# A two-layer decoder in one program: the minimum of the quantised sigmoid on ScalarE instead of VectorE

## The chip, the cores and the metric

One core of a Trainium2 chip runs the whole program. The time is the device time of one execution, in microseconds (us). Of several executions the median is given.

## The reference, cut to what matters

The model is a decoder of two layers on x of 16 x 256 x 256 (float32) with a context of 16 x 77 x 256. Five of its six blocks (a state-space block, a cross attention, a ternary feed-forward, a causal attention, a perceiver attention) come ahead of the block that the change touches, the quantised feed-forward of the second layer:

```python
def act_qdq(x):
    qmax = 2.0 ** (ACT_BITS - 1) - 1.0
    scale = jnp.maximum(jnp.max(jnp.abs(x)) / qmax, 1e-12)
    return jnp.clip(jnp.round(x / scale), -qmax - 1.0, qmax) * scale

def fixed_qdq_u16(x):
    scale = 1.0 / 65536.0
    return jnp.clip(jnp.round(x / scale), 0.0, 65535.0) * scale

x = act_qdq(x)
up = act_qdq(x @ lpbq_dequant(w_up).T)
gate = act_qdq(x @ lpbq_dequant(w_gate).T)
sig = fixed_qdq_u16(jax.nn.sigmoid(gate))
gate = act_qdq(gate * sig)
o = act_qdq(gate * up)
return o @ lpbq_dequant(w_down).T
```

Each `act_qdq` needs the largest absolute value over the whole tensor before a single element of its result can be made. So the block falls into stages with a barrier between them.

## The kernel before, in words

The first five blocks and the dequantising of the last block's weights are "strands" whose steps a planner interleaves on the engines; they take the first 3390 us or so. The change leaves them alone, but for one constant set at the start. The last block follows in an order written out by hand, in `quantised_steps`: each step has an engine, and every engine runs its own steps in the order of that list.

All 16 x 256 rows lie in SBUF at once, transposed: `big` holds the gate, 128 partitions x 6 chunks x 4096 columns of float32. The work is cut into NP = 8 pieces of 512 columns, so one piece is 128 x 3072 elements. Two buffers of a piece's size, `tmp[0]` (which lies in the tile `stage`) and `tmp[1]` (the tile `tmp`), take turns.

The stages, each ended by `scale(n)` (a small maximum on VectorE "mx", a maximum over the partitions on GpSimd "all", and on VectorE "inv", which makes the scale and its inverse):

1. Gate stage ("pj", "pjx", "pjm"): the gate is multiplied out and its largest absolute value is found. It ends with `scale(1)`.
2. Sigmoid stage, the one that the change touches. For each piece p, in the order of the list: on ScalarE "gr" (the gate divided by its scale, plus a constant RNE = 12582912 that rounds to whole numbers, in place, L1767), on GpSimd "gq" (minus RNE, times the scale, L1816), on TensorE "um" (three pairs of chunks of the up projection, into two PSUM banks each, L1678, only to find their largest value) and on VectorE "umx" (that maximum, L1724, three for a piece). One place later in the list, for piece p - 1: on ScalarE "sr" (the sigmoid into `tmp[p % 2]`, L1787, and its rounding times 65536 plus RNE, L1767 by the helper `rounded`), on VectorE "sx": subtract RNE and take the minimum with 65535 (L1730), multiply by 2^-16 and by the gate (L1732), and reduce the product to its largest absolute value (L1734). ScalarE therefore runs gr 0, gr 1, sr 0, gr 2, sr 1, ... gr 7, sr 6, sr 7, and VectorE umx 0, umx 1, sx 0, umx 2, sx 1, ... umx 7, sx 6, sx 7. "sr" of piece p waits for the multiplication ("si") of piece p - 2, which frees its buffer. Behind sx 7 come `scale(2)` and `scale(3)`.
3. Up stage ("rr", "pq", "up", "ur", "px"): the up projection is multiplied out again, this time to be rounded, and multiplied by the rounded gate. ScalarE's "rr" needs `scale(3)`; "ur" (L1800) empties the PSUM banks of "up" and stands behind "rr" on ScalarE. "px" on VectorE is L1739, L1742 and L1744. The 8 banks let TensorE run four pairs ahead, and no further until the first "ur" has run.
4. Down stage ("or", "oq", "dn", "lna" to "lnc", "final"): rounding, the last matmuls (L1687), and the layer norm of each batch.

The program text of a step is in `vector_quantised`, `scalar_quantised` and `gpsimd_quantised`. `F.done` and `F.inc` are the marks (semaphore counts) by which a step waits for another; a wait stands even between two steps of one engine where the second reads what the first wrote.

Of the kernel before, what the change touches and what calls it, by code (L numbers as in the profile page):

```python
# [10 lines left out]
ALU = mybir.AluOpType  # L11
ACT = mybir.ActivationFunctionType
# [4 lines left out]
P = 128  # L17
BANK = 512
NEG = -1e30
RNE = 12582912.0  # L20
EXP_LN = "natural_log_exp_and_others"

PE, DVE, SCALAR, POOL, SYNC = "tensor", "vector", "scalar", "gpsimd", "sync"
# [169 lines left out]
class Steps:  # L193
# [5 lines left out]
    def add(self, t, name, engine, cost, after=(), inner=(), psum=None):  # L199
        self.steps.append(Step(t, name, engine, cost, tuple(after), tuple(inner) + (name,) if engine != SYNC else (), psum))  # L200
# [223 lines left out]
def quantised_steps(B, NP, NF1):  # L424

    steps = []

    def add(name, engine, *inner):
        steps.append(Step(len(steps), name, engine, 0, (), (*inner, name) if engine != SYNC and name != ("table",) else (), None))

    def scale(n):
        add(("mx", n), DVE)
        add(("all", n), POOL)
        add(("inv", n), DVE, ("sc", n))

    def rows(p):
        add(("xr", p), SCALAR)
        add(("xq", p), DVE)

    def gate(p):  # L440
        for i in range(NF1):
            add(("pj", p, i), PE)
            add(("pjx", p, i), SCALAR)
            add(("pjm", p, i), DVE)

    def product(p):
        add(("or", p), SCALAR)
        add(("oq", p), DVE)

    scale(0)  # L450
    rows(0)
    rows(1)
    for p in range(NP):
        gate(p)
        if p + 2 < NP:
            rows(p + 2)
    scale(1)
    for p in range(NP + 1):
        if p < NP:
            add(("gr", p), SCALAR)  # L460
            add(("gq", p), POOL)
            for i in range(0, NF1, 2):
                add(("um", p, i), PE)
                add(("umx", p, i), DVE)
        if p > 0:
            add(("sr", p - 1), SCALAR, ("sg", p - 1))
            add(("sx", p - 1), DVE, ("sm", p - 1), ("si", p - 1))
    scale(2)
    scale(3)
    for p in range(NP):  # L470
        add(("rr", p), SCALAR)
        add(("pq", p), POOL)
        for i in range(0, NF1, 2):
            add(("up", p, i), PE)
            add(("ur", p, i), SCALAR)
        add(("px", p), DVE, ("uq", p), ("pr", p))
    scale(4)
    add(("table",), SCALAR)
    product(0)
    add(("row", 0), SYNC)  # L480
    add(("row", 1), SYNC)
    for b in range(B):
        if b % 2 == 0 and b // 2 + 1 < NP:
            product(b // 2 + 1)
        if b + 2 < B:
            add(("row", b + 2), SYNC)
        add(("dn", b), PE)
        add(("lna", b), DVE, ("dr", b), ("st", b), ("ag", b))
        add(("lnb", b), POOL)
        add(("lnc", b), DVE)  # L490
        add(("final", b), SYNC)
    return steps
# [13 lines left out]
def decoder_kernel(nc, I, out):  # L506
    B, T, D = I["x"].shape
    S2 = I["ctx"].shape[1]
    NT, ND = T // P, D // P
# [21 lines left out]
    W_MAX, A_MAX = 7.0, 32767.0  # L531
# [4 lines left out]
    ctx = ExitStack()  # L536
    with ctx:
# [13 lines left out]
        F = Strand(semaphore, "quantised", quantised_steps(B, NP, NF1), 1)  # L551
# [19 lines left out]
        def sb(scope, name, shape, dt=F32):  # L571
            return scope.enter_context(nc.sbuf_tensor(name, shape, dt))
# [9 lines left out]
        wq_dram = {n: dram(n + "_scaled", (P, ND, E)) for n in ("a_wq", "p_wq")}  # L582

        ident = sb(ctx, "ident", [P, P])
        constants = sb(ctx, "constants", [P, 1 + NT])
        rne, half = constants[:, 0:1], constants[:, 1:]
        amax5 = sb(ctx, "amax5", [P, B])

        def norm_tiles(scope, name, n):
# [1103 lines left out]
        def vector_quantised(e, g, s):  # L1693
            k = s[0]
            if k == "mx":
                n = s[1]
# [6 lines left out]
            elif k == "inv":  # L1703
                n = s[1]
                v = scales[:, n, :]
                g.wait_ge(*F.done(0, ("all", n)))
                e.tensor_scalar(v[:, 2:3], v[:, 1:2], 1.0 / A_MAX, 1e-12, ALU.mult, ALU.max).then_inc(*F.inc(0, ("sc", n)))
                g.wait_ge(*F.done(0, ("sc", n)))
                e.reciprocal(v[:, 3:4], v[:, 2:3]).then_inc(*F.inc(0, s))
            elif k == "xq":  # L1710
                p = s[1]
                g.wait_ge(*F.done(0, ("xr", p)))
# [13 lines left out]
            elif k == "sx":  # L1726
                p = s[1]
                gp = piece(big, p)
                g.wait_ge(*F.done(0, ("sr", p)))
                e.tensor_scalar(tmp[p % 2], tmp[p % 2], RNE, 65535.0, ALU.subtract, ALU.min).then_inc(*F.inc(0, ("sm", p)))  # L1730
                g.wait_ge(*F.done(0, ("sm", p)))
                e.scalar_tensor_tensor(gp, tmp[p % 2], 2.0 ** -16, gp, ALU.mult, ALU.mult).then_inc(*F.inc(0, ("si", p)))  # L1732
                g.wait_ge(*F.done(0, ("si", p)))
                e.tensor_reduce(part[:, 2, p:p + 1], gp, AX.XY, ALU.max, apply_absolute_value=True).then_inc(*F.inc(0, s))  # L1734
            elif k == "px":
# [27 lines left out]
        def scalar_quantised(e, g, s):  # L1763
            k = s[0]

            def rounded(a, inverse, mark):
                e.activation(a, a, ACT.Identity, bias=rne[:], scale=inverse).then_inc(*F.inc(0, mark))  # L1767
# [13 lines left out]
            elif k == "sr":  # L1781
# [4 lines left out]
                    g.wait_ge(*F.done(0, ("si", p - 2)))  # L1786
                e.activation(sl, piece(big, p), ACT.Sigmoid).then_inc(*F.inc(0, ("sg", p)))  # L1787
                g.wait_ge(*F.done(0, ("sg", p)))
                rounded(sl, 65536.0, s)
            elif k == "rr":  # L1790
                g.wait_ge(*F.done(0, ("inv", 3)))
                rounded(piece(big, s[1]), scale(3)[1], s)
# [50 lines left out]
        def _(e):  # L1843
            g = Gate(e)
            e.memset(ident[:], 0.0).then_inc(*SD.inc(0, "ident0"))
            e.memset(rne[:], RNE).then_inc(*SD.inc(0, "rne"))
            e.memset(half[:], -0.5).then_inc(*SD.inc(0, "half"))
            e.memset(causal[:], 0.0).then_inc(*SD.inc(0, "causal0"))
# [200 lines left out]
```

## Time and profile before

| | us |
|---|---|
| median of 3 runs | 3782.62 |
| lowest, highest | 3781.0, 3789.3 |
| the profiled execution | 3778.74 |
| its span in the trace | 3776.9 |

Busy time by engine, from the page (PE is TensorE's matmuls, PEld its weight loads, DVE VectorE, ACT ScalarE, POOL GpSimd):

```profile
PE 3242.3 (86%) x19044; PEld 2376.1 (63%) x19044; DVE 2586.3 (68%) x3719; ACT 2241.7 (59%) x5102; POOL 1840.2 (49%) x1937
PE banks L964 11%; PE banks L1079 6%; PE banks L1437 4%; PE banks L1447 4%; PE banks L1414 4%; PE banks L1426 4%; PE banks L1410 3%; POOL x_attn L1561 3%; PE banks L1408 3%; PE banks L1678 3%; PE banks L1082 3%; PE banks L1095 2%; PE banks L1117 2%; DMA cross_w<-w_ternary 2%; PE banks L780 2%
```

The first line is busy time, its share of the span and the number of instructions. The second is the chain of work that ended last, by line. Both are averages over the whole program, most of which is the strands. The sigmoid stage is about the stretch from 3479 to 3591 us of the span, the up stage from there to 3685, the down stage the rest.

In a timeline a row is: start, duration, engine, line, operation, result<-operands with their shapes, number of instructions, and in brackets the idle time before it and what ended it. A group of instructions has: line, engine, operation, result<-operands, shapes, number | busy us, mean ns | idle us before and what ended it. In a table of windows a row is: the stretch, its length, then busy us and number of instructions of each engine in the order above, the granted TensorE clock as a share of full speed (1.00 is 2.4 GHz, 0.50 is 1.2 GHz), the share of the DMA engines and GB/s.

### The profile page before, as it was taken

What the parts mean: (1) busy time and instruction counts of PE and PEld (TensorE: products, weight loads), DVE (VectorE), ACT (ScalarE), POOL (GpSimd) and SP (SyncE); (2) the same over time, 40 slices, a digit from 0 to 9 for tenths busy, and PEclk for the clock granted to TensorE, in tenths of its full rate; (3) what the DMA queues carried; (4) which work ended last, traced back from release to release, by engine and by line L of the source; (5) the groups of instructions that cost most, each with busy time, mean ns of one, the idle gap of its engine ahead of it and who ended that gap; (6) DMA issues with size and microseconds to landing.
All of it is one profiled execution on the core that took longest, in us unless ns stands there. A gap on an engine that the chain in (4) does not pass through costs nothing.

```text
span 3776.9 us, 51863 instructions
## 1 busy us (share of the span) xinstructions
PE 3242.3 (86%) x19044; PEld 2376.1 (63%) x19044; DVE 2586.3 (68%) x3719; ACT 2241.7 (59%) x5102; POOL 1840.2 (49%) x1937
## 2 busy tenths in 40 slices
PE   3167899999999999999999999999998989769879
PEld 2145667676767676767676767676776666544337
DVE  4777767686868777768686868686866642214985
ACT  4245666666666666666666666666665645324652
POOL 1556564646464646464646565656564622110321
PEclk8578999999999999999999999999999999879989
DMA  4011212121222222222222212222222221210002
GB/s 124 3 55 52 64 50 78 54 77 55 74 58 74 58 74 58 74 58 71 61 70 62 71 57 70 62 67 65 67 64 65 71 70 51 89 34 0 1 0 81
DMA packets 304301, 225.87 MB, mean 60 GB/s; under 512 B 25856, under 2 KB 298144, under 8 KB 299440
## 3 DMA queue, kind: packets, MB, share of 16 engines
q1 hardware_dynamic: 304048, 222.55, 19.3%
q8 instruction: 152, 2.49, 0.3%
q14 instruction: 101, 0.83, 0.1%
HBM read 209.90 MB, written 12.58 MB: 59 GB/s over the span
## 4 chain that ended last, share of the span: by engine, by line
PE 64%; DVE 12%; POOL 10%; ACT 6%; issue 3%; DMA 3%; SPq 1%; POOLq 0%; DVEq 0%; ACTq 0%
PE banks L964 11%; PE banks L1079 6%; PE banks L1437 4%; PE banks L1447 4%; PE banks L1414 4%; PE banks L1426 4%; PE banks L1410 3%; POOL x_attn L1561 3%; PE banks L1408 3%; PE banks L1678 3%; PE banks L1082 3%; PE banks L1095 2%; PE banks L1117 2%; DMA cross_w<-w_ternary 2%; PE banks L780 2%
## 5 line engine op out<-in xcount | busy, mean ns | idle before, releaser
L1561 POOL TENSOR_SCALAR x_attn<-x_attn,x_stat 128x333 f32<-128x333 f32 x512 | 380.0, 755 | 542.3 <-DVE x_stat L1488 542.2
L920 DVE TENSOR_TENSOR_SCAN states<-decay,states 128x1024 f32<-128x1024 f32 x256 | 591.5, 2332 | 0.0
L934 ACT ACTIVATE decay<-dtT,a_neg 128x255 f32<-128x255 f32 x1024 | 439.6, 499 | 114.8 <-DVE states L920 114.2
L949 POOL TENSOR_TENSOR y_sum<-y_sum,states 128x512 f32<-128x512 f32 x256 | 328.6, 1283 | 129.8 <-DVE states L924 129.6
L914 DVE TENSOR_TENSOR states<-uT,banks 128x1024 f32<-128x1024 f32 x256 | 309.1, 1212 | 113.5 <-POOL y_sum L951 104.3
L1542 ACT ACTIVATE x_attn<-banks 128x768 f32<-128x768 f32 x256 | 207.2, 809 | 239.7 <-PE banks L1437 238.8
L951 POOL TENSOR_TENSOR y_sum<-y_sum,states 128x512 f32<-128x512 f32 x256 | 328.5, 1283 | 20.1
L1484 DVE TENSOR_REDUCE x_stat<-banks 128x2 f32<-128x666 f32 x256 | 215.7, 843 | 175.2 <-PE banks L1429 173.8
L1354 POOL TENSOR_SCALAR a_attn<-a_attn,a_stat 128x128 f32<-128x128 f32 (+1 forms) x512 | 258.5, 523 | 146.3 <-DVE a_stat L1217 146.3
L924 DVE TENSOR_TENSOR states<-states,banks 128x1024 f32<-128x1024 f32 x256 | 304.6, 1202 | 0.0
L1437 PE MATMUL banks<-ident,x_attn 128*128 128x128 f32 x1536 | 222.1, 282 | 89.1 <-POOL x_attn L1561 60.4
L1534 ACT ACTIVATE x_attn<-banks,x_stat 128x333 f32<-128x333 f32 x512 | 269.9, 538 | 1.8 <-DVE x_stat L1484 1.7
L1212 DVE TENSOR_REDUCE a_stat<-banks 128x2 f32<-128x256 f32 (+1 forms) x256 | 130.7, 552 | 198.8 <-PE banks L1098 198.7
L1437 PEld LDWEIGHTS banks<-ident,x_attn 128*128 128x128 f32 x1536 | 173.1, 143 | 136.2 <-POOL x_attn L1561 110.8
L1079 PE MATMUL banks<-x3T,a_weight 128*128 128x256 f32 x1024 | 256.6, 394 | 1.0 <-issue 0.7
L1447 PE MATMUL banks<-x_attn,x_pair 128*64 128x256 f32 x1536 | 209.5, 411 | 42.0 <-ACT x_attn L1542 37.2
L1426 PE MATMUL banks<-x_pair 64*128 64x333 f32 x1024 | 213.3, 493 | 26.0 <-ACT x_pair L1526 15.8
L1310 ACT ACTIVATE a_attn<-banks,a_stat 128x128 f32<-128x128 f32 (+1 forms) x512 | 208.4, 426 | 34.5 <-DVE a_stat L1212 34.5
L1525 ACT ACTIVATE x_pair<-banks 128x845 f32<-128x845 f32 x128 | 112.3, 877 | 193.1 <-PE banks L1414 192.9
L1079 PEld LDWEIGHTS banks<-x3T,a_weight 128*128 128x128 f32 x1024 | 188.0, 194 | 41.5 <-issue 20.1
L1338 POOL TENSOR_TENSOR c_attn<-c_attn,l_stat 128x1232 f32<-128x1232 f32 x64 | 170.6, 2667 | 85.1 <-DVE l_stat L1182 65.5
L1302 ACT ACTIVATE a_pair<-banks 128x768 f32<-128x768 f32 x128 | 103.7, 811 | 180.5 <-PE banks L1082 180.5
(247 smaller groups left out, 7406.4 us busy)
## 6 DMA issues: line engine op xcount, KB each, us to landing
cross_w<-w_ternary SPq DMA_DIRECT2D x32, 1024.0 KB, 4.9
a_weight<-a_wq_scaled SPq DMA_DIRECT2D x128, 128.0 KB, 2.5
a_weight<-a_wk SPq DMA_DIRECT2D x128, 128.0 KB, 2.5
a_weight<-a_wv SPq DMA_DIRECT2D x128, 128.0 KB, 2.4
x_weight<-p_wq_scaled SPq DMA_DIRECT2D x128, 128.0 KB, 2.5
x_weight<-p_wk SPq DMA_DIRECT2D x128, 128.0 KB, 2.5
x_weight<-p_wv SPq DMA_DIRECT2D x128, 128.0 KB, 2.3
wo<-a_wo SPq DMA_DIRECT2D x16, 1024.0 KB, 5.7
```

Source lines behind the costliest of these rows:

```text
L914: e.tensor_tensor(state[i], uT[b % 2][:, 2 * i:2 * i + 2, :].unsqueeze(2).to_broadcast([P, 2, 2, T]), each("B"), ALU.mult).then_inc(*S.inc ...
L920: e.tensor_tensor_scan(f, d, f, 0.0, ALU.mult, ALU.add).then_inc(*S.inc(b, s))
L924: e.tensor_tensor(state[i], state[i], each("C"), ALU.mult).then_inc(*S.inc(b, s))
L934: m = e.activation(decay[c // 2][:, c % 2, q, 1:T], dtT[b % 2][:, c, 1:T], ACT.Exp, scale=a_neg[:, c, 2 * n + q:2 * n + q + 1])
L949: e.tensor_tensor(part_of, part_of, state[i][:, :, 0, :], ALU.add).then_inc(*S.inc(b, ("acc", n, i, 0)))
L951: e.tensor_tensor(part_of, part_of, state[i][:, :, 1, :], ALU.add).then_inc(*S.inc(b, s))
L964: m = e.matmul(bank[:, t * D:(t + 1) * D], lhs[:, c, t * P:(t + 1) * P], w[:, c, :], start=c == 0, stop=c == n - 1)
L1079: e.matmul(bank[:, i * T:(i + 1) * T], w[:, i, c, :], x3T[:, c, :], start=c == 0, stop=c == ND - 1)
L1426: e.matmul(both[:, j, 0:KEYS], sl[o:o + HD, t * P:(t + 1) * P], sl[o:o + HD, x_k0:x_k0 + KEYS], start=True, stop=False)
L1437: m = e.transpose(both[:, j, i * P:(i + 1) * P], x_probs[v % 2][:, j, i * P:(i + 1) * P], ident[:])
L1447: m = e.matmul(bank[o:o + HD, :], sl[:, at + o:at + o + HD], x_probsT[p % 2][:, j, i * T:(i + 1) * T], start=i == 0, stop=i == NK - 1)
L1561: m = e.tensor_scalar(pr, pr, stat[:, 2, j:j + 1], 1.0, ALU.mult, ALU.mult)
```

## The change

The order of `quantised_steps` stays. In "sr", ScalarE runs a third pass behind the rounding: Relu of (RNE + 65535) - x, with a new constant `top` as its bias and -1 as its scale, in place. With x = RNE + n, n being the rounded sigmoid, this is max(0, 65535 - n) = 65535 - min(n, 65535). In "sx", VectorE no longer runs L1730; the multiplication takes (that value - 65535) times the gate, which is -min(n, 65535) times the gate. The product is now 65536 times as large and has the opposite sign. The absolute maximum goes into scale 3, which is made with the factor 2^-16; the inverse of scale 3 is multiplied by -2^-16 in one more small operation on VectorE. What "rr" and "pq" make of the product is then what it was.

```diff
-        add(("inv", n), DVE, ("sc", n))
+        add(("inv", n), DVE, ("sc", n), *([("rc", n)] if n == 3 else []))
...
-            add(("sr", p - 1), SCALAR, ("sg", p - 1))
-            add(("sx", p - 1), DVE, ("sm", p - 1), ("si", p - 1))
+            add(("sr", p - 1), SCALAR, ("sg", p - 1), ("sn", p - 1))
+            add(("sx", p - 1), DVE, ("si", p - 1))
...
-        constants = sb(ctx, "constants", [P, 1 + NT])
-        rne, half = constants[:, 0:1], constants[:, 1:]
+        constants = sb(ctx, "constants", [P, 2 + NT])
+        rne, half, top = constants[:, 0:1], constants[:, 1:1 + NT], constants[:, 1 + NT:]
...
+                if n == 3:
+                    e.tensor_scalar(v[:, 2:3], v[:, 1:2], 2.0 ** -16 / A_MAX, 1e-12, ALU.mult, ALU.max).then_inc(*F.inc(0, ("sc", n)))
+                    g.wait_ge(*F.done(0, ("sc", n)))
+                    e.reciprocal(v[:, 3:4], v[:, 2:3]).then_inc(*F.inc(0, ("rc", n)))
+                    g.wait_ge(*F.done(0, ("rc", n)))
+                    e.tensor_scalar(v[:, 3:4], v[:, 3:4], -2.0 ** -16, None, ALU.mult).then_inc(*F.inc(0, s))
...
-                e.tensor_scalar(tmp[p % 2], tmp[p % 2], RNE, 65535.0, ALU.subtract, ALU.min).then_inc(*F.inc(0, ("sm", p)))
-                g.wait_ge(*F.done(0, ("sm", p)))
-                e.scalar_tensor_tensor(gp, tmp[p % 2], 2.0 ** -16, gp, ALU.mult, ALU.mult).then_inc(*F.inc(0, ("si", p)))
+                e.scalar_tensor_tensor(gp, tmp[p % 2], 65535.0, gp, ALU.subtract, ALU.mult).then_inc(*F.inc(0, ("si", p)))
...
-                rounded(sl, 65536.0, s)
+                rounded(sl, 65536.0, ("sn", p))
+                g.wait_ge(*F.done(0, ("sn", p)))
+                e.activation(sl, sl, ACT.Relu, bias=top, scale=-1.0).then_inc(*F.inc(0, s))
...
+            e.memset(top, RNE + 65535.0)
```

## Rows read from the trace of the kernel before

**Rows 1.** Busy time by stretches, a window in the sigmoid stage.

```profile
3500.00:3550.00 50.00, 46.81 (x109) 20.17 (x108) 49.72 (x25) 40.04 (x15) 21.39 (x5) 1.00 0.00 0
```

**Rows 2.** The chain that ended last: start, us, what; end of the stage.

```profile
3498.03 1.22 DVE part L1724
...
3585.78 3.35 DVE part L1734
...
3589.23 0.13 issue
...
3590.66 0.16 DVE scales L1707
...
3591.05 2.95 ACT big L1767
```

**Rows 3.** Groups by line and form, VectorE, 3498 to 3589.1 us.

```profile
L1734 DVE TENSOR_REDUCE part<-big 128x1 f32<-128x3072 f32 x8 | 26.8, 3353 | 0.3
L1724 DVE TENSOR_REDUCE part<-banks 128x1 f32<-128x1024 f32 x19 | 22.1, 1214 | 2.2 <-PE banks L1678 2.2
...
L1730 DVE TENSOR_SCALAR tmp<-tmp 128x3072 f32<-128x3072 f32 x4 | 7.0, 1750 | 0.0
```

**Rows 4.** Timeline of VectorE in the sigmoid stage.

```profile
3499.18 3.69 DVE L1730 TENSOR_SCALAR stage<-stage 128x3072 f32<-128x3072 f32 x1
...
3526.58 3.36 DVE L1732 SCALAR_TENSOR_TENSOR big<-stage,big 128x3072 f32<-128x3072 f32 x1
...
3538.42 3.36 DVE L1732 SCALAR_TENSOR_TENSOR big<-tmp,big 128x3072 f32<-128x3072 f32 x1
...
3580.60 1.75 DVE L1730 TENSOR_SCALAR tmp<-tmp 128x3072 f32<-128x3072 f32 x1
3582.39 3.36 DVE L1732 SCALAR_TENSOR_TENSOR big<-tmp,big 128x3072 f32<-128x3072 f32 x1
```

**Rows 5.** Groups by line and form, ScalarE, 3480 to 3590 us.

```profile
L1767 ACT ACTIVATE big<-big,constants,scales 128x3072 f32<-128x3072 f32 x8 | 23.4, 2934 | 1.8 <-DVE scales L1709 1.8
...
L1787 ACT ACTIVATE stage<-big 128x3072 f32<-128x3072 f32 x4 | 11.0, 2761 | 9.6 <-DVE big L1732 6.7 <-POOL big L1816 2.9
L1787 ACT ACTIVATE tmp<-big 128x3072 f32<-128x3072 f32 x4 | 11.0, 2760 | 12.6 <-DVE big L1732 12.6
L1787 ACT ACT_TABLE_LOAD x1 | 1.3, 1283 | 0.0
```

**Rows 6.** Timeline of ScalarE, from the first sigmoid on.

```profile
3489.84 2.77 ACT L1787 ACTIVATE stage<-big 128x3072 f32<-128x3072 f32 x1 [2.90 <-POOL big L1816]
3492.64 2.85 ACT L1767 ACTIVATE stage<-stage,constants 128x3072 f32<-128x3072 f32 x1
3495.41 2.93 ACT L1767 ACTIVATE big<-big,constants,scales 128x3072 f32<-128x3072 f32 x1
3498.24 2.75 ACT L1787 ACTIVATE tmp<-big 128x3072 f32<-128x3072 f32 x1
```

**Rows 7.** Timeline of GpSimd in the sigmoid stage.

```profile
3498.43 2.82 POOL L1816 TENSOR_SCALAR big<-big,scales 128x3072 f32<-128x3072 f32 x1 [5.81 <-ACT big L1767]
...
3526.78 5.85 POOL L1816 TENSOR_SCALAR big<-big,scales 128x3072 f32<-128x3072 f32 x1 [5.98 <-ACT big L1767]
```

**Rows 8.** Timeline of TensorE, end of the sigmoid stage and the up stage.

```profile
3570.03 10.57 PE L1678 MATMUL banks<-xqT,upT 128*128 128x512 f32 x24 [1.27 <-DVE part L1724]
3595.14 70.42 PE L1678 MATMUL banks<-xqT,upT 128*128 128x512 f32 x160 [14.54 <-ACT stage L1800]
```

**Rows 9.** Timeline of VectorE at the program's start.

```profile
0.94 0.06 DVE L1847 MEMSET constants<- 128x2 f32 x1
```

**Rows 10.** Windows: PE and PEld alone in the first row, all in the second.

```profile
3598.00:3599.00 1.00, 1.00 (x4) 0.51 (x3) 0.91 0.00 0
...
3689.00:3691.00 2.00, 2.00 (x7) 1.63 (x7) 0.00 (x0) 2.00 (x1) 0.00 (x0) 0.67 0.00 0
```

More of the change, by code:

```diff
@@ L1706, in vector_quantised @@
                 g.wait_ge(*F.done(0, ("all", n)))
-                e.tensor_scalar(v[:, 2:3], v[:, 1:2], 1.0 / A_MAX, 1e-12, ALU.mult, ALU.max).then_inc(*F.inc(0, ("sc", n)))
-                g.wait_ge(*F.done(0, ("sc", n)))
-                e.reciprocal(v[:, 3:4], v[:, 2:3]).then_inc(*F.inc(0, s))
+                if n == 3:
[4 more added lines that the diff above has]
+                    e.tensor_scalar(v[:, 3:4], v[:, 3:4], -2.0 ** -16, None, ALU.mult).then_inc(*F.inc(0, s))
+                else:
+                    e.tensor_scalar(v[:, 2:3], v[:, 1:2], 1.0 / A_MAX, 1e-12, ALU.mult, ALU.max).then_inc(*F.inc(0, ("sc", n)))
+                    g.wait_ge(*F.done(0, ("sc", n)))
+                    e.reciprocal(v[:, 3:4], v[:, 2:3]).then_inc(*F.inc(0, s))
             elif k == "xq":
```

## The prediction, as put on record before the result was known

> **What bounds the kernel now.** I read the page first, then the busy time by stretches, the chain of waits from 3400 us on, the groups of VectorE and ScalarE in the stretch of the changed steps, and the timelines of the engines there. The change touches steps that run once, in the last 380 us, so only a stretch of some 100 us of the 3776.9 us span is in play. In the windows VectorE is busy 49.7 of 50 us from 3500 to 3550, where ScalarE has 40.0 and GpSimd 21.4 [rows 1]. The chain of waits says the same: from 3498.03 until 3589.13 it goes through VectorE alone, and then hands over: the maximum of the last piece, GpSimd's reduction over partitions, two small operations, and ScalarE's first rounding of the next stage at 3591.05 [rows 2]. So what ends this stage is the last reduction of L1734, and everything later (the up stage, 3591 to 3685, and the down stage to the end) hangs on it by a fixed distance.
>
> In that stage VectorE does for each of 8 pieces: three reductions of PSUM (3 x 1.21 us less a little overlap), the subtract-and-minimum (1.75 us where alone), the multiplication (3.36) and the reduction of the product (3.35) [rows 3]. From one piece's multiplication at 3526.58 to the next one's at 3538.42 is 11.84 us [rows 4]. ScalarE does gate rounding, sigmoid and sigmoid rounding, and then waits 3.35 us each period for a free buffer (12.6 us in 3 waits for `tmp`, 6.7 in 2 for `stage`) [rows 5]: VectorE is late and ScalarE is ahead.
>
> **VectorE's side of the change.** The subtract-and-minimum L1730 goes in each of 8 pieces. From its start to the start of the multiplication behind it is 1.79 us (3580.60 to 3582.39) [rows 4]. The first took 3.69 us (3499.18), 1.94 longer than the others, while GpSimd's operation of 3498.43 was running on the same tile `big`; start to start 3.72. So VectorE loses 3.72 + 7 x 1.78 = 16.2 us of work. The multiplication keeps its form (one scalar and two tensors, 128x3072), so it keeps 3.36 us; a subtraction in the place of the first multiplication I cost at nothing, between -0.1 and +0.1 us for a piece, since the reduction of this size too, a quite different operation, takes 3.35 [rows 3]. Its period would be 11.84 - 1.78 = 10.06 us.
>
> **ScalarE's side.** A third full-size pass goes into each piece. The trace of before has no Relu. Nearest rows: sigmoid 2.76 us (no pointer operand), rounding with a pointer for the bias 2.85, gate rounding with two pointers 2.93, all 128x3072 [rows 5, 6]. Relu has a pointer bias and a constant scale, the rounding's form: 2.85. Bounds 2.76 and 2.93. It waits for the rounding before it, as the rounding waits for the sigmoid: 2.80 us from start to start for a sigmoid of 2.77 (3489.84 to 3492.64), so 0.03 of wait. Without a wait the next one starts 2.77 after the start of a 2.85 one (3492.64 to 3495.41), and 2.83 after a 2.93 one [rows 6]. The new period of ScalarE is then
>
> gate rounding 2.83 + sigmoid 2.79 + rounding, now waited for, 2.88 + Relu 2.77 = 11.27 us.
>
> That is more than VectorE's 10.06: the bound moves from VectorE at 11.84 to ScalarE at 11.27. Does anything stop ScalarE from running through? Its wait for the buffer (the multiplication two pieces back) ends some 10 us before it is asked (the multiplication is done 3.4 us after the Relu of its piece, the next sigmoid into that buffer comes 2.83 + 8.44 + 2.83 us after that Relu). GpSimd's scaling of the gate: it takes 2.82 us where it gets on, 5.85 when it starts beside the multiplication (3526.78, the multiplication having begun at 3526.58) [rows 7]. In the new order a gate rounding of 2.93 starts as a multiplication starts (the one stands behind the same Relu for which the other waits), so GpSimd asks 2.95 us into the 3.36 and loses 0.4; its result is needed more than 8 us later. TensorE produces a piece in 24 matmuls, some 10.3 us when it runs through (70.42 us for the 160 from 3595.14 on, with a slow start) [rows 8], and is not the bound either: it only sets when the third PSUM reduction of a piece can run, which is up to 1 us before the multiplication.
>
> **The sum.** ScalarE's first sigmoid starts at 3489.84 [rows 6], before the change as after it. The sigmoid of piece 6 then starts at 3489.84 + 6 x 11.27 = 3557.4. Piece 7 has no gate rounding ahead of it (that order stays): its sigmoid starts 2.79 + 2.88 + 2.77 = 8.44 later, at 3565.9, and its Relu ends 2.79 + 2.88 + 2.85 = 8.52 after that, at 3574.4. VectorE is free by then (piece 6 is ready at 3566.0 and takes 3.39 + 3.35 = 6.74, to 3572.7). The last product and reduction end at 3574.4 + 6.74 + 0.03 = 3581.2, against 3585.78 + 3.35 = 3589.13 now [rows 2]. Gain 8.0 us. So of 16.2 us that VectorE sheds, half is given back: ScalarE comes up as the bound, and the last piece now goes through one more pass of 2.9 us where it lost one of 1.8.
>
> Scale 3 gets one more small operation on VectorE, on the path between the stages: 0.16 us as its neighbour of the same form at 3590.66, with 0.02 behind it [rows 2]: -0.18. The new constant is one MEMSET of 0.06 us on VectorE at the start, where VectorE then waits from 5 to 31 us for a transfer [rows 9]: nothing; if that cover were gone, 0.02 us, as these overlap. Gain 7.8 us.
>
> The up stage: 4 groups of matmuls are done ahead, then TensorE sits idle from 3580.6 to 3595.14 until the first bank is freed, its granted clock falls to 0.50 (1.2 GHz) and, at 0.91 in the microsecond from 3598, is back at 2.4 GHz at about 3598.2 [rows 8, 10]. After the change TensorE has no gaps in the stage, its last group ends near 3573.7 and it restarts near 3587.4: 13.7 us idle instead of 14.5. The clock falls all the same. The restart at 3685.15 took until about 3690.3 (0.67 from 3689 to 3691) [rows 10], 5.2 us against 3.1; if the new restart falls like that one, 2.1 us more run at half speed and about 1.1 us of the gain go. I take 0, bounds -1.1 and +1.5 (no slow stretch at all).
>
> Against the profiled execution, 3778.74 us, that makes 3770.9. The median of the runs shown is 3.9 us higher, 3782.62, with runs from 3781.0 to 3789.3. The timed runs are what the result is read from, so the forecast is 3782.62 - 7.8 = 3774.8 us.
>
> **Weighed against a rule.** In the rows, minimum and subtraction for 3072 columns cost VectorE 1.75 us, and no pass of ScalarE at this size costs under 2.76 [rows 3, 5]. The Trainium skill's page "ScalarE: Activation LUTs", section "Rules for kernel authors", says that relu and min belong on VectorE rather than on ScalarE. The trace agrees in the prices, and taken as a verdict the rule would have the kernel no faster, which is rival (b)'s result. I follow the waits instead: ScalarE has 3.35 us spare in a period of 11.84 and is asked for 2.88 [rows 5].
>
> **The rivals.**
> (a) VectorE stays the bound and the full 16.2 us come off: 3778.74 - 16.0 = 3762.7, or 3766.6 on the median. For that Relu would have to take ScalarE under 1.6 us; no row of this size is under 2.76. Chance 0.04.
> (b) Same mechanism, but most of the gain under the limit of measurement (0.2% of 3780 is 7.6 us, about what a measurement of this kernel can tell from no change). The margin is 0.2 us: 0.03 us more for each Relu, or the longer slow restart of 1.1 us, bring it under. Relu at 2.93 takes 8 x 0.07 = 0.6, both together leave 6.1; a wait before Relu like the 0.13 seen around GpSimd's reduction [rows 2] would take another 0.8 and leave 5.3. Time 3777.3 on the median. For it: three small terms that can hardly go the other way but for the clock. Chance 0.15 for a gain of 3 to 6.5.
> (c) Slower: Relu is not among the functions that are loaded with the sigmoid, so ScalarE reloads before Relu and again before the next sigmoid. One load is 1.28 us, and the stage has just one, at its start, though sigmoid and rounding alternate [rows 5]. The period would be 11.27 + 2 x 1.28 = 13.83, piece 6's sigmoid at 3572.8, piece 7's at 3572.8 + 8.44 + 2.57 = 3583.8, its Relu's end 8.52 + 1.28 later at 3593.6, the stage's end at 3600.4, 11.3 later than now and with the 0.18 a loss of 11.5: 3790.2, or 3794.1 on the median. It decides as soon as a load costs over 0.5 us. For it: no Relu is seen anywhere in the trace; against: Identity runs behind the sigmoid without a load. Chance 0.05.
> The Trainium skill's page "ScalarE: Activation LUTs", section "Table sets: the hidden batching unit", has relu in every set, which speaks against (c). By the same page a switch of set costs 1.38 us of draining beside the load, and 15 switches would then take some 20 us more.
>
> **How the numbers follow.** The forecast has 0.76, with gains from 6.5 to 9.5; I give two thirds of it, 0.50, to over 0.2%, and 0.26 to within. With (a) faster is 0.54. Within 0.2% gets 0.26 + 0.13 of (b) = 0.39. Slower gets 0.05 of (c) and 0.02 of (b) with the runs' own spread of some us: 0.07. The range: 3771.0 from a gain of 9.5 and a run or two at the low edge, down to 3769.5; above, (b)'s 5.3 gives 3777.3, and 3 us for where the median of a few runs falls, 3780.5. Left out are (a), (c) and the ends of the spread.
>
> **What would show it.** In the changed kernel ScalarE should run without idle from the first sigmoid to the last Relu, 30 passes in all with a period near 11.27, with one table load; VectorE should idle about 1.2 us a period before the multiplication, released by Relu; the multiplication should stay at 3.36 and GpSimd's scaling fall from 5.85 to about 3.2. The first rounding of the next stage should start near 3583.3 instead of 3591.05. The forecast is wrong if ScalarE idles, if Relu is not 2.85, if a load stands between the passes, or if what is won by 3583 is lost again in the up stage, whose length (3591.05 to the restart at 3685.15) should stay 94.1 us.

## The result

| | before | changed |
|---|---|---|
| median of 15 runs, us | 3781.0 | 3772.7 |
| lowest, highest | 3775.48, 3789.73 | 3768.57, 3783.16 |
| ratio of the runs to those of the kernel before | | 0.9978, 95% interval 0.9969 to 0.9987 |
| the profiled execution | 3778.74 | 3775.4 |

The changed kernel is 0.22% faster, 8.3 us of 3781.0, with an interval of 0.13% to 0.31%. The forecast was 3774.8 us and a gain of 7.8. Of the 2.1 us between the forecast and the median, 1.6 are the kernel before's own, whose median went from 3782.62 in 3 runs to 3781.0 in 15.

The profile of the changed kernel shows the new bound. A window in the sigmoid stage, columns as in [rows 1]:

```profile
3500.00:3550.00 50.00, 50.00 (x118) 22.23 (x117) 44.85 (x22) 49.74 (x19) 14.68 (x5) 1.00 0.00 0
```

VectorE has gone from 49.72 to 44.85 of 50 us, ScalarE from 40.04 to 49.74, and TensorE, at 50.00 instead of 46.81, has no gap in this window any more. ScalarE's timeline, answering to [rows 6]:

```profile
3493.12 2.77 ACT L1793 ACTIVATE stage<-big 128x3072 f32<-128x3072 f32 x1 [2.27 <-POOL big L1824]
3495.93 2.85 ACT L1773 ACTIVATE stage<-stage,constants 128x3072 f32<-128x3072 f32 x1
3498.81 2.85 ACT L1797 ACTIVATE stage<-stage,constants 128x3072 f32<-128x3072 f32 x1
3501.57 2.94 ACT L1773 ACTIVATE big<-big,constants,scales 128x3072 f32<-128x3072 f32 x1
3504.41 2.75 ACT L1793 ACTIVATE tmp<-big 128x3072 f32<-128x3072 f32 x1
...
3574.87 2.86 ACT L1797 ACTIVATE tmp<-tmp,constants 128x3072 f32<-128x3072 f32 x1
3586.61 2.95 ACT L1773 ACTIVATE big<-big,constants,scales 128x3072 f32<-128x3072 f32 x1 [8.88 <-DVE scales L1713]
```

L1797 is Relu: 2.85 us, 2.76 to the start of the next pass. No row between the first sigmoid and the last Relu has an idle time in brackets. VectorE's multiplication, with what it waits for, and GpSimd's scaling, answering to [rows 4] and [rows 7]:

```profile
3503.09 3.35 DVE L1738 SCALAR_TENSOR_TENSOR big<-stage,big 128x3072 f32<-128x3072 f32 x1
...
3546.79 3.36 DVE L1738 SCALAR_TENSOR_TENSOR big<-stage,big 128x3072 f32<-128x3072 f32 x1 [1.13 <-ACT stage L1797]
...
3558.05 3.36 DVE L1738 SCALAR_TENSOR_TENSOR big<-tmp,big 128x3072 f32<-128x3072 f32 x1 [1.13 <-ACT tmp L1797]
...
3577.76 3.36 DVE L1738 SCALAR_TENSOR_TENSOR big<-tmp,big 128x3072 f32<-128x3072 f32 x1 [1.69 <-ACT tmp L1797]
```

```profile
3504.61 4.52 POOL L1824 TENSOR_SCALAR big<-big,scales 128x3072 f32<-128x3072 f32 x1 [8.71 <-ACT big L1773]
...
3527.15 3.15 POOL L1824 TENSOR_SCALAR big<-big,scales 128x3072 f32<-128x3072 f32 x1 [7.72 <-ACT big L1773]
```

From 3546.79 to 3558.05 is 11.26 us: the period has gone from 11.84 to 11.26, and VectorE now waits 1.13 us in it for Relu. One group and one restart complete it: a single table load in the stage, answering to [rows 5], and TensorE's restart, answering to [rows 8]:

```profile
L1793 ACT ACT_TABLE_LOAD x1 | 1.3, 1283 | 0.0
```

```profile
3590.70 71.14 PE L1678 MATMUL banks<-xqT,upT 128*128 128x512 f32 x160 [13.26 <-ACT stage L1808]
```

**Where the time went.** The end of the program cut at four starts: the first gate rounding, the first sigmoid, the first rounding of the up stage, the first matmul of the down stage.

| us | before | changed | difference |
|---|---|---|---|
| from the span's start to the first gate rounding | 3479.86 | 3483.77 | +3.91 |
| to the first sigmoid | 9.98 | 9.35 | -0.63 |
| to the first rounding of the up stage | 101.21 | 93.49 | -7.72 |
| up stage | 94.10 | 94.82 | +0.72 |
| down stage | 91.75 | 92.17 | +0.42 |
| span | 3776.9 | 3773.6 | -3.3 |

The 3.91 us arise in the strands, which the change leaves alone but for the constant; an experiment below takes up whether the new constant does it. Behind the first gate rounding the changed kernel is 7.21 us shorter. In the experiments I give the length of the sigmoid stage from the first gate rounding to the first rounding of the up stage: 111.19 before, 102.84 changed.

### The profile page after: what moved, and what is told of

Read it like the earlier page. It is cut to its first block, busy times and chain, and to the rows that moved or that the text cites. A ratio compares the mean times of both kernels' runs of the same rounds, so it can differ in the third digit from the quotient of the medians.

```text
span 3773.6 us, 51865 instructions
## 1 busy us (share of the span) xinstructions
PE 3244.6 (86%) x19044; PEld 2378.5 (63%) x19044; DVE 2571.8 (68%) x3713; ACT 2263.7 (60%) x5110; POOL 1831.9 (49%) x1937
## 4 chain that ended last, share of the span: by engine, by line
PE 62%; POOL 10%; DVE 10%; ACT 8%; issue 6%; DMA 3%; SPq 1%; POOLq 0%; DVEq 0%; ACTq 0%
PE banks L964 11%; PE banks L1079 6%; PE banks L1437 4%; PE banks L1447 4%; PE banks L1414 4%; PE banks L1426 4%; PE banks L1410 3%; POOL x_attn L1561 3%; PE banks L1408 3%; PE banks L1082 3%; PE banks L1117 2%; PE banks L1095 2%; DMA cross_w<-w_ternary 2%; PE banks L780 2%; PE banks L1687 2%
```

## The experiments

All ratios are to the kernel before, run on the same chip.

**1. Is ScalarE's pace the bound?** Three kernels change the work of one engine each. Leaving out Relu, and with it the minimum:

```diff
-                e.scalar_tensor_tensor(gp, tmp[p % 2], 65535.0, gp, ALU.subtract, ALU.mult).then_inc(*F.inc(0, ("si", p)))
+                e.scalar_tensor_tensor(gp, tmp[p % 2], RNE, gp, ALU.subtract, ALU.mult).then_inc(*F.inc(0, ("si", p)))
...
-                rounded(sl, 65536.0, ("sn", p))
-                g.wait_ge(*F.done(0, ("sn", p)))
-                e.activation(sl, sl, ACT.Relu, bias=top, scale=-1.0).then_inc(*F.inc(0, s))
+                rounded(sl, 65536.0, s)
```

The factor on the inverse of scale 3 is 2^-16 here instead of -2^-16, as the product keeps its sign.

> The changed kernel without the Relu pass; the minimum with 65535 is left out of the computation. The stage is measured from the start of the first gate rounding to the start of the first rounding of the up stage: 111.2 us in the kernel before, 102.8 in the changed one. Theory A (the changed stage runs at ScalarE's pace, 11.27 us a piece, and then through one last product and reduction): ScalarE falls to 8.4 a piece, VectorE (10.06) and TensorE (10.3) become the bound, and the stage is 96.5 us, 6.3 shorter than in the changed kernel. Rival B (the gain came from VectorE and GpSimd no longer hindering each other, 5.85 to 3.15 us, and the sum of VectorE's work is what counts): VectorE's work is as in the changed kernel, so the stage stays at 102.8.

Stage 96.62 us, ratio 0.9961 (0.9945 to 0.9976). Theory A had 96.5. From the second to the seventh VectorE's multiplications now start 10.0 to 10.3 us apart. Rival B, for which nothing should have moved, falls.

Relu and a further pass of VectorE:

```diff
+                e.tensor_scalar(tmp[p % 2], tmp[p % 2], 0.0, 65535.0, ALU.subtract, ALU.min).then_inc(*F.inc(0, ("sm", p)))
+                g.wait_ge(*F.done(0, ("sm", p)))
                 e.scalar_tensor_tensor(gp, tmp[p % 2], 65535.0, gp, ALU.subtract, ALU.mult).then_inc(*F.inc(0, ("si", p)))
```

> The changed kernel with Relu on ScalarE and, behind it, a further pass of VectorE of the removed one's form and size (minus 0, minimum with 65535, which changes nothing). Theory A: VectorE at 11.84 a piece is the bound again and ScalarE's third pass hides in its slack: the stage is 109.3 us, 6.5 longer than in the changed kernel and 1.9 shorter than before, since the first such pass no longer meets GpSimd's operation. If it still meets it, 111.2. Rival C (a third pass on ScalarE always costs its 2.9 us a piece): 111.2 + 23 = 134 us.

Stage 112.98 us, ratio 1.0007 (0.9997 to 1.0017). Rival C's 134 is out: the third pass of ScalarE does hide behind a slower VectorE. But the stage is 3.7 us more than the 109.3 of theory A, and VectorE's timeline in this kernel says where:

```profile
3505.92 3.36 DVE L1740 SCALAR_TENSOR_TENSOR big<-stage,big 128x3072 f32<-128x3072 f32 x1
...
3517.76 5.86 DVE L1740 SCALAR_TENSOR_TENSOR big<-tmp,big 128x3072 f32<-128x3072 f32 x1
...
3530.32 2.77 DVE L1738 TENSOR_SCALAR stage<-stage 128x3072 f32<-128x3072 f32 x1
```

while GpSimd's in the same kernel has

```profile
3517.39 3.03 POOL L1826 TENSOR_SCALAR big<-big,scales 128x3072 f32<-128x3072 f32 x1 [5.42 <-ACT big L1775]
3528.66 2.82 POOL L1826 TENSOR_SCALAR big<-big,scales 128x3072 f32<-128x3072 f32 x1 [8.24 <-ACT big L1775]
```

A scaling that begins 0.37 us ahead of the multiplication goes with 5.86 - 3.36 = 2.5 us more for it, another with 1.0 more for the extra pass (2.77 instead of 1.75): together 3.5 of the 3.7. The prediction had looked only at the other direction, GpSimd held up by VectorE.

A second Relu:

```diff
-                e.activation(sl, sl, ACT.Relu, bias=top, scale=-1.0).then_inc(*F.inc(0, s))
+                e.activation(sl, sl, ACT.Relu, bias=top, scale=-1.0).then_inc(*F.inc(0, ("sn2", p)))
+                g.wait_ge(*F.done(0, ("sn2", p)))
+                e.activation(sl, sl, ACT.Relu, bias=zero, scale=1.0).then_inc(*F.inc(0, s))
```

(`zero` is one more constant.)

> The changed kernel with a second Relu (of a value that is 0 or more, so it changes nothing) behind the first. Theory A: each piece takes ScalarE 2.88 us more, 14.15, nothing hides it: the stage is 102.8 + 8 x 2.88 = 125.9 us, and the whole 23 us or 0.61% slower than the changed kernel. Rival B (VectorE's work and its port decide): 102.8, no change, or a few us where ScalarE's surplus shows at the end.

Stage 126.22 us, 23.4 longer; ratio 1.0035 (1.0021 to 1.0048), 0.57% over the changed kernel's. Eight passes of 2.88 are 23.0, so nothing of a further pass is hidden. The three kernels together show ScalarE as the bound: take its pass away and the stage loses 6.2 us, add one and every microsecond shows, slow VectorE down to 11.84 a piece and the pass hides.

**2. Does the new constant cost anything in the strands?**

```diff
-        constants = sb(ctx, "constants", [P, 1 + NT])
+        constants = sb(ctx, "constants", [P, 2 + NT])
...
+            e.memset(top, RNE + 65535.0)
```

> The kernel before with nothing but the new constant: the wider tile of constants and one more MEMSET. In the profile of the changed kernel the first gate rounding starts at 3483.8 us against 3479.9 before, 3.9 later, though the strands ahead of it are untouched. Theory: that is the spread of the executions; the ratio to the kernel before is 1.000 within its interval. Rival: the constant costs some us in the strands (another address or order): ratio 1.001 (3.9 of 3780), and the changed kernel's gain in the stage was larger than the time shows.

Ratio 1.0000 (0.9988 to 1.0011), stage 110.39 us. The first gate rounding of its profiled execution starts at 3483.51; in the other kernels' profiles it lies between 3476.46 and 3484.82, though the strands are the same in all. So a start that is 3.9 us later in one profile says nothing. The interval would not show a cost under 4 us for certain, but no sign of one is left.

**3. Sharing the passes out.** ScalarE late at 11.27 us and VectorE with 1.13 to spare suggest giving some pieces back:

```diff
+                if p in ON_VECTOR:      # (0, 5)
+                    e.tensor_scalar(tmp[p % 2], tmp[p % 2], RNE, 65535.0, ALU.subtract, ALU.min).then_inc(*F.inc(0, ("sm", p)))
+                    g.wait_ge(*F.done(0, ("sm", p)))
+                    e.scalar_tensor_tensor(gp, tmp[p % 2], -1.0, gp, ALU.mult, ALU.mult).then_inc(*F.inc(0, ("si", p)))
+                else:
...
+                if p in ON_VECTOR:
+                    rounded(sl, 65536.0, s)
+                else:
...
```

In each of the two places the code behind `else` is that of the changed kernel.

> The changed kernel, but pieces 0 and 5 without Relu: VectorE does their subtraction and minimum as in the kernel before, and multiplies by -1 and the gate. Theory A (per piece ScalarE 11.27 with Relu and 8.4 without; VectorE 10.06 without the minimum and 11.84 with it; whoever is late at the end decides): ScalarE is relieved of 5.8 us, VectorE takes on 3.6 us of its 1.1 us slack a piece, TensorE's 10.3 a piece comes close, and a hand-made schedule with these durations ends 4.2 us earlier: the stage (first gate rounding to first rounding of the up stage) 98.6 us against 102.8. If VectorE's pass meets GpSimd's operation, up to 2.5 of it are lost each time. Rival D (the moved bound is the last piece's tail alone): no gain, 102.8, since the last piece is as before.

Stage 103.40 us, ratio 0.9985 (0.9975 to 0.9995): no gain over the changed kernel, though for another reason than rival D's. Two multiplications of this kernel take 4.57 us; experiment 5 takes that up.

**4. The wait behind GpSimd's reduction.** In the changed kernel GpSimd's reduction ends at 3483.35 and its next operation starts at 3490.27, with data that was ready at 3486.7:

```profile
3483.00 0.35 POOL L1820 PARTITION_ALL_REDUCE scales<-scales  x1 [89.40 <-DVE scales L1702]
3490.27 5.63 POOL L1824 TENSOR_SCALAR big<-big,scales 128x3072 f32<-128x3072 f32 x2 [6.92 <-ACT big L1773]
```

(The second row is the scalings of pieces 0 and 1.) Moving piece 0's to VectorE:

```diff
-            add(("gq", p), POOL)
+            if p:
+                add(("gq", p), POOL)
             for i in range(0, NF1, 2):
                 add(("um", p, i), PE)
                 add(("umx", p, i), DVE)
+                if p == i == 0:
+                    add(("gq", 0), DVE)
...
+            elif k in ("gq", "pq"):
+                p, n = s[1], 1 if k == "gq" else 3
+                g.wait_ge(*F.done(0, ("gr" if n == 1 else "rr", p)))
+                e.tensor_scalar(piece(big, p), piece(big, p), RNE, scale(n)[0], ALU.subtract, ALU.mult).then_inc(*F.inc(0, s))
...
-                    if s.name == ("gq", 0):
+                    if s.name == ("gq", 1):
                         first_phase_over(g)
```

The last lines are GpSimd's waits for the end of all strands; they stand ahead of its first scaling, and so go to piece 1's. They are a rival for the delay in this stage: GpSimd's part of the gap could be these waits. The up stage has no such waits, and there the changed kernel's gap is 7.14 us.

> The changed kernel with the first piece's gate scaling on VectorE instead of GpSimd, behind its first PSUM maximum. In every profile GpSimd's first scaling starts 6.7 to 7.6 us after the end of its reduction over partitions (3483.35 to 3490.27 in the changed kernel), though its data is ready 3.5 us earlier. Theory E (GpSimd is held up for some 7 us behind that reduction, and the first sigmoid waits for it): the first sigmoid starts when ScalarE is through with two gate roundings and the table load, 7.1 us after the first gate rounding instead of 9.35; the stage is 100.6 us, 2.2 shorter. GpSimd's own first scaling, now piece 1's, still starts 6.7 us or more behind the reduction. Rival: the wait is in the data (gate rounding 0): then VectorE's operation starts as late and the stage stays at 102.8.

The first half holds: the first sigmoid starts 7.09 us after the first gate rounding, and GpSimd's first scaling, now piece 1's, 7.2 us behind the reduction. The second half fails: the stage is 103.15 us, ratio 0.9980 (0.9970 to 0.9990). The head start of 2.3 us got lost on the way. The end of the first Relu, and VectorE, in this kernel:

```profile
3493.28 2.85 ACT L1804 ACTIVATE stage<-stage,constants 128x3072 f32<-128x3072 f32 x1
```

```profile
3498.67 1.23 DVE L1739 TENSOR_REDUCE part<-banks 128x1 f32<-128x1024 f32 x1 [2.21 <-PE banks L1681]
3499.81 5.29 DVE L1745 SCALAR_TENSOR_TENSOR big<-stage,big 128x3072 f32<-128x3072 f32 x1
...
3511.80 4.57 DVE L1745 SCALAR_TENSOR_TENSOR big<-tmp,big 128x3072 f32<-128x3072 f32 x1
...
3523.07 4.58 DVE L1745 SCALAR_TENSOR_TENSOR big<-stage,big 128x3072 f32<-128x3072 f32 x1
```

and GpSimd:

```profile
3499.07 2.83 POOL L1831 TENSOR_SCALAR big<-big,scales 128x3072 f32<-128x3072 f32 x1 [8.99 <-ACT big L1780]
3510.34 2.83 POOL L1831 TENSOR_SCALAR big<-big,scales 128x3072 f32<-128x3072 f32 x1 [8.44 <-ACT big L1780]
3521.61 2.83 POOL L1831 TENSOR_SCALAR big<-big,scales 128x3072 f32<-128x3072 f32 x1 [8.45 <-ACT big L1780]
```

Read the two together. The scaling of 3510.34 ends at 3513.17, 1.4 us behind the start of the multiplication at 3511.80, which takes 4.57 instead of 3.36. With that, VectorE's period is 10.06 + 1.21 = 11.27, exactly ScalarE's, and it doesn't catch up: GpSimd's scalings come in ScalarE's rhythm, and each multiplication but the last two is stretched by what VectorE would have gained, 1.21 us, the first by 1.93. The Trainium skill's page "SBUF — State Buffer", section "SBUF: two separate sides", says that a VectorE operation with two SBUF inputs and a GpSimd operation that reads SBUF exclude each other, the later one being blocked until the earlier is through. The traces agree in both directions: 4.57 and 5.29 us for the multiplication here and 5.86 in the kernel with both passes, 5.85 for the scaling in [rows 7].

The same step in the up stage:

```diff
-        add(("pq", p), POOL)
+        add(("pq", p), POOL if p else DVE)
```

(VectorE's code for the scaling is the one above.)

> The changed kernel with the first piece's scaling in the up stage (step pq 0) on VectorE instead of GpSimd. In the changed kernel that operation starts at 3593.14, 7.1 us behind the reduction's end and 3.6 behind its data, and VectorE's first product at 3597.49. Theory E: VectorE's first product starts near 3594.7; VectorE gets ahead of GpSimd in each period, and the stage ends with the last rounding of ScalarE instead of 3.7 us behind it: from the first rounding of the stage to the first matmul of the down stage 91.0 us instead of 94.8 (94.1 before the change). Rival: VectorE stays locked to TensorE's pace of 10.3 us a piece in its present phase and the length stays within 0.5 us of 94.8.

Up stage 90.97 us, ratio 0.9972 (0.9961 to 0.9982); VectorE's first product starts at 3595.57 in this kernel's profile, 8.1 us after the first rounding of the stage instead of 10.9. Here the phase turns the right way: VectorE gets ahead of GpSimd's scalings, its first pass over "up" (L1745 in the changed kernel, L1749 here) falls from 3.60 us to 1.82, and now it is GpSimd that takes 5.01. First the changed kernel, then this one:

```profile
3615.35 3.60 DVE L1745 TENSOR_SCALAR stage<-stage,scales 128x3072 f32<-128x3072 f32 x1
```

```profile
3612.33 1.82 DVE L1749 TENSOR_SCALAR stage<-stage,scales 128x3072 f32<-128x3072 f32 x1 [1.51 <-ACT stage L1812]
...
3615.23 5.01 POOL L1828 TENSOR_SCALAR big<-big,scales 128x3072 f32<-128x3072 f32 x1 [5.10 <-ACT big L1777]
```

All together, that is both scalings of piece 0 on VectorE and the minimum of piece 2 on VectorE instead of Relu:

> Both scalings of piece 0 on VectorE, and piece 2 without Relu (its minimum on VectorE). Theories A and E together: sigmoid stage 97.7 us (5.1 shorter than in the changed kernel by the same schedule), up stage 91.0 (3.8 shorter), 8.9 us in all, a ratio to the kernel before of 0.9978 - 0.0023 = 0.9955. If only one of them holds, 4 to 5 us, 0.9966.

Sigmoid stage 100.25 us, up stage 90.61, ratio 0.9959 (0.9945 to 0.9974). The up stage as expected, the sigmoid stage 2.5 us short of it, with multiplications of 5.29 and 4.57 us in it.

**5. The collision, taken out.** GpSimd's scaling is in no hurry; it is told to let the multiplication go first:

```diff
                 g.wait_ge(*F.done(0, ("gr" if n == 1 else "rr", p)))
+                if n == 1 and p >= 2:
+                    g.wait_ge(*F.done(0, ("si", p - 2)))
                 e.tensor_scalar(piece(big, p), piece(big, p), -RNE, scale(n)[0], ALU.add, ALU.mult)
```

added to the kernels of 4 and 3:

> e6_gq0 (the first sigmoid 2.3 us earlier, yet the stage 103.15 us instead of 100.6) with one wait more: GpSimd's scaling of piece p starts only when VectorE has done the multiplication of piece p - 2. In e6 VectorE's multiplications took 5.29 once and then 4.57, 4.58, 4.57, 4.57, 4.58 us instead of 3.36, each begun 0.3 us after a GpSimd scaling. Theory F (with ScalarE earlier against VectorE, GpSimd's operation comes just ahead of the multiplication instead of behind it; the multiplication is held up 1.21 us a piece, and VectorE's 10.06 + 1.21 = 11.27 follows ScalarE's period a fixed 1.2 us and more late, so the head start never reaches the end): with the wait all multiplications take 3.36 and the stage is 100.6 us. Rival: TensorE's or ScalarE's own pace ate the head start; then the stage stays at 103.

> e8_all (stage 100.25 instead of 97.7; multiplications of 5.29 and 4.57 us in it) with the same wait of GpSimd's scaling for the multiplication two pieces back. Theory F: stage 97.7 us by the schedule without hindrance, 2.5 less than e8; with the up stage at 90.6 the ratio to the kernel before is 0.9959 - 0.0007 = 0.9952. Rival: no change against e8, 100.2.

> e5_mixed (pieces 0 and 5 without Relu; stage 103.4 us where 98.6 were expected; multiplications of 4.00, 4.57 and 4.57 us, and the first minimum of VectorE at 3.38 instead of 1.75) with the same wait. Theory F: the multiplications fall to 3.36, the first minimum still meets the scaling of piece 2 or not (1.6 us), and the stage is 98.6 to 100.2 us. Rival: 103.4, for a reason of its own in the mixture.

| added to | stage without the wait | with it | expected | ratio without it | ratio with it |
|---|---|---|---|---|---|
| piece 0's scaling on VectorE | 103.15 | 100.64 | 100.6 | 0.9980 | 0.9966 (0.9953 to 0.9980) |
| all three | 100.25 | 97.75 | 97.7 | 0.9959 | 0.9949 (0.9935 to 0.9963) |
| minima of pieces 0 and 5 on VectorE | 103.40 | 98.67 | 98.6 to 100.2 | 0.9985 | 0.9971 (0.9961 to 0.9981) |

The first of them, VectorE and then GpSimd:

```profile
3510.49 3.35 DVE L1745 SCALAR_TENSOR_TENSOR big<-tmp,big 128x3072 f32<-128x3072 f32 x1
...
3552.93 3.36 DVE L1745 SCALAR_TENSOR_TENSOR big<-tmp,big 128x3072 f32<-128x3072 f32 x1 [1.13 <-ACT tmp L1804]
```

```profile
3514.01 2.84 POOL L1833 TENSOR_SCALAR big<-big,scales 128x3072 f32<-128x3072 f32 x1 [7.48 <-DVE big L1745]
```

Multiplication and scaling are back at 3.35 and 2.84, and VectorE waits for Relu again, as in the changed kernel. The mixture with the wait is 4.2 us under the changed kernel's 102.84, which puts rival D out. The control is the wait alone on the changed kernel:

> The changed kernel with nothing but the wait of GpSimd's scaling for the multiplication two pieces back. Theory F: in the changed kernel the multiplications already come 0.3 us or more ahead of the scalings (all 3.35 or 3.36 us), so there is nothing to mend: the stage stays at 102.8 (102.2 to 103.2 by where the first scaling falls), the ratio at 0.998. Rival (the wait helps in itself, by sparing something else): the stage is 2 us or more shorter, as in the two kernels that had it.

Stage 102.76 us, ratio 0.9979 (0.9968 to 0.9990): nothing. So the wait gains only where the multiplications were stretched.

The kernel with all three edits and the wait is the best that came out: a median of 3760.99 us beside 3779.83 for the kernel before, 0.51% faster, where the change alone gives 0.22%. In all three pairs the intervals of the ratios with and without the wait overlap; that the wait helps is shown by the length of the stage (2.5, 2.5 and 4.7 us), not by the time. In the profile of this best kernel the up stage takes 91.95 us, not the 90.61 of the kernel without the wait, and eats half of the 2.5 us. The wait doesn't touch that stage. The clock does it: it is back at 2.4 GHz 6.2 us after TensorE's restart at 3585.62 instead of 3.5.

```profile
3591.00:3592.00 1.00, 1.00 (x3) 0.46 (x2) 1.00 (x1) 0.68 (x1) 1.00 (x1) 0.59 0.00 0
```

## Why the prediction came out as it did

Point by point:

- *VectorE sheds 16.2 us.* All eight multiplications take 3.35 or 3.36; the subtraction in them costs nothing. Right.
- *ScalarE's period of 11.27, Relu at 2.85.* 11.26 and 2.85 (sometimes 2.86), no idle time. Right, and shown as the bound by taking a pass away (-6.2 us) and adding one (+23.4). One reading is too smooth: the 12.6 us of waits for `tmp` before the change are 3.10, 3.35 and 6.19 us, so 3.35 a period is the value of the middle pieces. The sum doesn't rest on it.
- *First sigmoid to first rounding of the up stage: 7.8 us less.* 7.72. The forecast of 3583.3 in the timeline of before is 3489.84 + 93.49 = 3583.33. From the last multiplication's start to the first rounding of the up stage it is 8.85 us instead of 8.66: the one more small operation costs 0.19, forecast 0.18.
- *The first sigmoid starts as before.* It starts 0.63 us earlier behind the first gate rounding, 9.35 instead of 9.98 us. In the profiles with piece 0's scaling on GpSimd this lies between 9.12 and 9.98 whatever the kernel, so I take it as spread. It stands in no term of the sum.
- *VectorE idle 1.2 us a period, GpSimd's scaling at 3.2.* 1.13 and 3.15 once the stage has settled; the first two scalings that meet a multiplication still take 4.52 and 3.55.
- *TensorE idle 13.7 us, the clock falling all the same.* 13.26, and it fell. I had taken 0 for the restart, with a bound of -1.1. The clock was back at about 3595.2, 4.5 us after the restart at 3590.70 against 3.0 before; the 160 matmuls took 71.14 us instead of 70.42, and the up stage 94.82 instead of 94.10. This term was mis-sized by 0.7 us in the profiled execution, within its bound.

```profile
3595.00:3596.00 1.00, 1.00 (x3) 0.41 (x2) 0.00 (x0) 1.00 (x2) 1.00 (x1) 0.91 0.00 0
```

  In the 11 profiles in which the up stage's code is as before the stage's length follows this time, with half a microsecond for each microsecond at 1.2 GHz: 94.10 us where the clock is back after 3.0, 94.23 after 3.3, 94.46 after 3.8, 94.82 after 4.5, 95.15 after 5.1, 95.21 after 5.3. The two with the old sigmoid stage are the two shortest, the other nine are 94.77 on average, so 0.6 us of loss would have been a better term than 0. Two profiles are too few to say that the change makes the return longer; the kernel in which VectorE is slowed down to its old pace has 94.66.
- *The down stage.* Its 0.42 us stood in no term. From its restart TensorE runs at 1.2 GHz for about 5.3 us before the change and 6.0 after it, which at half speed makes some 0.35 of them.
- *No table load.* One in the stage, as before. The Trainium skill's page "ScalarE: Activation LUTs", section "Table sets: the hidden batching unit", has relu in every set, and the trace agrees; rival (c) is out. The rule of the Trainium skill's same page, section "Rules for kernel authors", that relu and min belong on VectorE agrees with the trace in the price, 2.85 us against 1.75, and not in the verdict: with VectorE late by 3.35 us a piece, the dearer engine was the right one for the 0.57 us a piece between the old period and the new, and then became the bound itself.
- *Rival (a)* is out by 11.27 > 10.06, *rival (b)* came close: with the up and down stage's 0.7 and 0.4 taken off, the profiled pair gains 7.2 us behind the first gate rounding. The timed gain, 8.3, lies on the other side of 0.2%, but its interval (4.9 to 11.7 us) holds both. That it comes within 0.5 us of the forecast 7.8 is in part luck: the interval reaches 3.4 us each way, and in the profiled pair the 0.63 won ahead of the first sigmoid offsets part of the 1.14 lost in the up and down stages.

What I missed did not matter here and would have mattered one step further. I argued that GpSimd loses 0.4 us behind the multiplication and nothing else follows. That the multiplication can lose as much behind GpSimd, I never asked, and I let each multiplication start right behind its Relu. The first does not: it waits for the last PSUM reduction of piece 1, whose time TensorE sets. In the changed kernel that reduction is

```profile
3501.95 1.23 DVE L1732 TENSOR_REDUCE part<-banks 128x1 f32<-128x1024 f32 x1 [2.21 <-PE banks L1678]
```

and the multiplication starts at 3503.09, 1.4 us after its Relu's end at 3501.66. A scaling starts 2.95 us after the end of a Relu, here at 3504.61, so the order is the good one by 1.5 us. With the first sigmoid 2.3 us earlier TensorE is no earlier, and the multiplication starts 3.7 us after its Relu's end (3496.13 to 3499.81): the order turns over, and the gain is gone. That is why four of my own expectations failed (the further pass on VectorE, the mixture, the earlier first sigmoid, all edits together), all with the same way of scheduling that had been right for the change.

## What to carry to other kernels

When a pass moves from the late engine to one with slack, work out both new periods and the tail of the last piece: here 16.2 us of work shed became 7.7, as VectorE's period fell by 1.78 us a piece but the stage's only by 0.57, to that of ScalarE. Where two engines take turns at a resource, ask for each pair of operations which comes first, and which of them can afford to be second; a wait on the one that can afford it cost nothing in the control and gave 2.5 to 4.7 us where the order was wrong. Where an engine's period equals another's to the hundredth without idle time, look for an operation that is longer than elsewhere: here it was locked to the other by such a collision and not by a wait.

## What the runs showed of the hardware

- An engine held up in this way is recorded as busy: the multiplication has 4.57, 5.29 or 5.86 us instead of 3.36, with no idle time and no releaser. The reduction of a product (one SBUF operand) takes 3.35 or 3.36 us in all of the profiles, though scalings ran beside it. The subtract-and-minimum has one SBUF operand too and was stretched, from 1.75 to 3.69 us [rows 4], to 3.38 and to 2.77, so a single operand does not by itself keep an operation of VectorE clear of GpSimd.
- Behind its reduction over partitions GpSimd's next scaling starts after 6.7 to 7.6 us, where its data is there by then (6.9 in the changed kernel's sigmoid stage, 7.1 in its up stage; 6.8 to 7.6 in the four kernels in which the sigmoid stage's next scaling was piece 1's). A second reduction, behind the first, starts after 0.55. The reduction itself takes 0.35 to 0.38. The Trainium skill's page "GPSIMD Engine Reference", section "Instruction dispatch", has the first call of freshly loaded code pay about 6 us more, without an instruction in the profile; that this is what happens here fits the size, and was not tested. Moving one operation to VectorE took 2.3 us off the start of one stage and 3.9 off the length of the next.
- TensorE's return from 1.2 to 2.4 GHz took 3.0 us from its restart in the up stage in one execution and 6.2 in another, of the 14 profiled, and each microsecond of it costs the stage a half. The idle time ahead does not order them: 3.0 us after 14.5 idle, 4.5 after 13.3, 5.1 after 19.9, 6.2 after 8.2.
